# Six readiness classes for the token tiles, two token tiles in place of four summed on TensorE

**Profile.** The page is one execution under the profiler, slowest core; times in us unless marked ns, Lnnn a source line. Parts: engine busy times, 40 slices in busy tenths (PEclk is TensorE's granted clock), DMA queues, the critical chain, the costliest instruction groups (busy, mean ns, idle before and its releaser), DMA issues.

```text
span 458.5 us, 9080 instructions; the slowest of 8 cores (446.7 to 458.5 us)
## 1 busy us (share of the span) xinstructions
PE 424.3 (93%) x2581; PEld 219.5 (48%) x2581; DVE 264.8 (58%) x565; ACT 243.4 (53%) x389; POOL 145.9 (32%) x204
## 2 busy tenths in 40 slices
PE   8679999999999999999999699879999999999990
PEld 3235555555555555555554454434444455545430
DVE  0237767767768676677884624722231314999973
ACT  1135454455436665665547763435445454778676
POOL 8993000000051010111325115254444445475110
PEclk9889999999999999999999999999999999999996
DMA  7999999999299996976899889143334238797777
GB/s 86 160 154 170 169 157 155 188 163 165 48 141 214 209 199 165 172 111 90 125 155 216 217 279 244 69 139 111 122 104 121 93 120 245 213 311 226 250 251 299
DMA packets 33628, 78.23 MB, mean 171 GB/s; under 512 B 5412, under 2 KB 7460, under 8 KB 33584
## 3 DMA queue, kind: packets, MB, share of 16 engines
q0 software_dynamic: 23424, 48.29, 57.9%
q1 hardware_dynamic: 10160, 29.38, 20.1%
HBM read 85.80 MB, written 24.38 MB: 240 GB/s over the span
## 4 chain that ended last, share of the span: by engine, by line
PE 56%; DVE 16%; DMA 9%; ACT 7%; issue 6%; another core or an unknown queue 3%; POOL 2%; DVEq 0%; ACTq 0%; POOLq 0%; SPq 0%
PE psP L400 32%; PE pr L526 12%; PE psY L423 8%; DMA W<-xh 5%; DVE z L980 2%; DVE bns L739 2%; DVE z L978 2%; DMA xr<-xt 2%; DVE bns L740 2%; PE psX L488 2%; DVE X L980 1%; DMA gb<-y_d 1%; DVE X L978 1%; ACT X L1150 1%
## 5 line engine op out<-in xcount | busy, mean ns | idle before, releaser
L400 PE MATMUL psP<-W 128*128 128x384 bf16 (+1 forms) x960 | 172.5, 340 | 7.3 <-DMA W<-xh 6.5
L526 PE MATMUL pr<-W,xsT 128*128 x624 | 144.5, 382 | 5.8 <-issue 4.1
L400 PEld LDWEIGHTS psP<-W 128*128 128x128 bf16 x960 | 93.3, 98 | 81.9 <-issue 13.5
L526 PEld LDWEIGHTS pr<-W,xsT 128*128 128x128 bf16 x624 | 59.3, 98 | 77.7 <-issue 16.7
L285 POOL DMA_DIRECT2D W<-we x64 | 34.4, 687 | 178.8 <-PE psP L400 178.6
L1179 ACT CAST yb<-pr 128x1024 bf16<-128x1024 f32 x39 | 39.4, 1010 | 70.1 <-PE pr L526 45.8
L1130 ACT ACTIVATE th<-psP 128x384 f32<-128x384 f32 (+1 forms) x40 | 20.4, 510 | 88.4 <-PE psP L400 88.4
L314 POOL DMA_INDIRECT y_d<-yb,ri x37 | 41.5, 1121 | 77.0 <-ACT yb L1179 58.4
L305 POOL DMA_INDIRECT xg<-x_d,gi x39 | 41.4, 1061 | 31.0 <-PE psX L488 14.5
L1173 ACT COPY xsT<-psX 128x1024 bf16<-128x1024 bf16 x39 | 39.6, 1016 | 7.4 <-remote 6.1
L423 PE MATMUL psY<-wob,X 128*128 128x512 bf16 x176 | 39.8, 379 | 0.0
(11 more groups left out here) (217 smaller groups left out, 390.9 us busy)
## 6 DMA issues: line engine op xcount, KB each, us to landing
W<-we POOLq DMA_DIRECT2D x64, 256.0 KB, 20.0
xr<-xt SPq DMA_DIRECT2D x16, 512.0 KB, 9.7
W<-wp POOLq DMA_DIRECT2D x24, 256.0 KB, 29.7
x_d<-X SPq DMA_DIRECT2D x16, 256.0 KB, 7.4
gb<-y_d SPq DMA_DIRECT2D x8, 512.0 KB
out<-z SPq DMA_DIRECT2D x7, 512.0 KB, 7.1
W<-xh POOLq DMA_DIRECT2D x16, 192.0 KB, 38.5
out<-X SPq DMA_DIRECT2D x5, 512.0 KB, 5.9
```

The costliest lines, as they stand in the source:

```text
L400: ins = t.matmul(psP[n % 4][:, 0:CHUNKS[c][1] * 128], wcol(ec, kind, dc), xcol(c, dc), start=(dc == 0), stop=(dc == DC - 1))
L526: ins = t.matmul(ps[:, h * 512:(h + 1) * 512], xsT[j % NX][:, dc * 128:(dc + 1) * 128], W[dc][:, bass.ds(col + 512 if h else col, 512)], s ...
```

**Starting point.**

| what | value |
|---|---|
| median of the timed runs | 454.68 us (451.98 to 455.9) |
| the profiled execution, its own time | 460.06 us |
| its span on the slowest core (core 7) | 458.5 us |
| spans of the eight cores | 446.7 to 458.5 us, clock 0.975 to 0.984 |
| PE / DVE / ACT / POOL busy | 93% / 58% / 53% / 32% |
| expert matmuls (L526) | x624, 144.5 us busy |
| add of one half of a bias tile (L706, X<-psB,X) | x12, 692 ns each; 52.8 us of idle time before them, ended by PE psR L560 |
| small tensor-tensor steps of the slot arithmetic (L706, 128x16) | 0.17 to 0.18 us each, one every 0.28 us |

**Computes.**

```python
k, v, r = x @ Wk.T, x @ Wv.T, sigmoid(x @ Wr.T)
# scan over tokens: wkv = state + exp(time_first) * k*v ; state = decay * state + k*v
x = layernorm(x + (r * wkv) @ Wo.T)
p = softmax(x @ W_router.T + b_router)          # top 2 of 8 kept, not renormalised
x = layernorm(x + sum_e p[e] * (x @ W_experts[e].T + b_experts[e]))
```

**Change tried.** The slot order gets six classes (token tiles 0-3, 4-7, 8-9, 10-11, 12-13, 14-15), ready after 16, 23, 27, 31, 35 and 39 slot tiles. VectorE combines 14 token tiles, TensorE sums tiles 14 and 15. The bias matmuls, now 14, stand two slot tiles later, and VectorE's combines stand between its bias adds. The slot arithmetic of both groups is longer, with an exchange of places (`move`) around slot tile 9.

```diff
-TC = 12
+TC = 14
-ATILES = 23
-CTILES = 31
+CUTS = (4, 8, 10, 12, 14, 16)
+READY = {0: 16, 4: 23, 8: 27, 10: 31, 12: 35}
-ORDER = (13, 12, 14, 15)
+ORDER = (14, 15)
-FINALS = {27: 0, 29: 2, 32: 4, 34: 6}
+FINALS = {20: (0, 0), 21: (0, 1), 23: (2, 0), 24: (2, 1), 27: (4, 0), 28: (4, 1), 30: (6, 0), 31: (6, 1),
+          32: (8, 0), 33: (8, 1), 35: (10, 0), 36: (10, 1)}
...
@@ gpsimd @@
-            for i in ORDER:
-                g.dma_start(out=W[i - TC][:, 0:2048], in_=rows(i)).then_inc(d_gt[i - TC], 16)
+            g.wait_ge(pe_tr, NT)
+            for k in range(2):
+                g.dma_start(out=gplace(TC, k), in_=rows(TC)[:, k * 1024:(k + 1) * 1024]).then_inc(d_gt[0], 16)
+            g.wait_ge(z_done, 12)
+            g.dma_start(out=gb[2][:, :], in_=rows(TC + 1)).then_inc(d_gt[1], 16)
...
@@ tensor, after slot tile j @@
-                if j in (8, 17):
-                    gtr((j - 8) // 9)
-                if 9 <= j < 17:
-                    bias(j - 9)
-                if 18 <= j < 18 + TC - 8:
-                    bias(j - 10)
-                if j == 23:
+                if j in (8, 19):
+                    gtr((j - 8) // 11)
+                if j == 10:
                     gates_of()
+                if 11 <= j < 19:
+                    bias(j - 11)
+                if 20 <= j < 20 + TC - 8:
+                    bias(j - 12)
...
@@ vector, slots of the first eight token tiles, part 1 @@
-                    step(tt(et(rcb), rk, per_exp(segs), ALU.is_ge))
-                    step(tt(et(rcb), et(rcb), per_exp(delt), ALU.mult))
-                    step(tt(et(rca), rk, per_exp(cbeg), ALU.add))
-                    step(tt(rca[:, 0:n], rca[:, 0:n], rcb[:, 0:n], ALU.add))
-                    pairs(grp, rca)
+                    step(tt(et(rca), rk, per_exp(cbeg), ALU.add))
+                    for k in range(3):
+                        step(tt(et(rcb), rk, per_exp(cbeg, SA + k * 8), ALU.is_ge))
+                        step(tt(et(rcb), et(rcb), per_exp(cend, SA + k * 8), ALU.mult))
+                        step(tt(rca[:, 0:n], rca[:, 0:n], rcb[:, 0:n], ALU.add))
...
@@ vector, order of the work @@
-            slots(0, (0,))
+            slots0(0)
             unit(NF + 11)
-            slots(0, (1,))
+            slots0(1)
             unit(NF + 12)
+            slots0(2)
             offsets(0)
...
             experts_of(0)
+            places()
             norm(14)
...
-            for i in range(TC):
-                bias(i)
             v.wait_ge(pe_gs, 1)
             v.tensor_copy(out=gslot[:], in_=psR[:, 0:2]).then_inc(gs_done, 1)
-            for i in range(TC):
+            for i in range(8):
+                bias(i)
+            for i in range(3):
                 combine(i)
-                if 2 <= i < 6:
-                    diagonals(TC + i - 2)
-                if i == 7:
+            bias(8)
+            combine(3)
+            for i in range(9, 13):
+                bias(i)
+            combine(4)
+            bias(13)
+            for i in range(5, TC):
+                combine(i)
+                if i in (6, 7):
+                    diagonals(TC + i - 6)
+                if i == 11:
                     picks()
...
@@ sync @@
             def load(i):
-                if i in (0, TA):
+                if i in READY:
                     for k in range(3):
-                        sy.wait_ge(d_ys[k], 16 * len(range(k, ATILES if i == 0 else CTILES, 3)))
+                        sy.wait_ge(d_ys[k], 16 * len(range(k, READY[i], 3)))
```

More of the change, by code:

```diff
@@ L37 @@
 NT = 39
-ATILES = 23
-CTILES = 31
-HI = ((0, ATILES), (EARLY, NT - EARLY))
+CUTS = (4, 8, 10, 12, 14, 16)
+NA = CUTS.index(TA) + 1
+NB = len(CUTS) - NA
+SA, SB = 8 * (NA + 2), 8 * NB
+READY = {0: 16, 4: 23, 8: 27, 10: 31, 12: 35}
+HI = ((0, READY[4]), (EARLY, NT - EARLY))
 NG = 4
@@ L90, in build_nc @@
         sum_q = osb("sum_q", [128, 128], BF16)
-        one16 = osb("one16", [128, 16], BF16)
+        one32 = osb("one32", [128, 32], BF16)
+        wexp = osb("wexp", [128, SA + SB], BF16)
         wrt_sb = osb("wrt_sb", [128, DC * NE], BF16)
@@ L100, in build_nc @@
         eidx = osb("eidx", [128, NE])
-        kthr = osb("kthr", [128, 32])
         jidx = osb("jidx", [128, NT + 1], BF16)
@@ L126, in build_nc @@
         rf = osb("rf", [128, 2 * TT])
[L127 to L133, removed]
+        cntA, cntT = osb("cntA", [128, NE]), osb("cntT", [128, SB])
+        segs, cend, cbeg = osb("segs", [128, SA + SB]), osb("cend", [128, SA + SB]), osb("cbeg", [128, SA + SB])
+        ceT = osb("ceT", [128, 8 * len(CUTS)])
+        delt, offs = osb("delt", [128, SB]), osb("offs", [128, SB + 8])
+        tec, move = osb("tec", [128, 2]), osb("move", [128, 8])
         te = osb("te", [128, 2], I32)
@@ L143, in build_nc @@
         den = osb("den", [128, TT])
-        tbase, away = osb("tbase", [128, 8]), osb("away", [128, 8])
-        early, gslot = osb("early", [128, 8]), osb("gslot", [128, 2])
+        tbase, away = osb("tbase", [128, 4]), osb("away", [128, 4])
+        early, gslot = osb("early", [128, 4]), osb("gslot", [128, 2])
         gdA, gdB = osb("gdA", [128, 8 * TA], BF16), osb("gdB", [128, 8 * TB], BF16)
@@ L167, in build_nc @@
         with ExitStack() as ph2:
-            rcd = osb("rcd", [128, 16 * TB], F32, ph2)
+            rcd = osb("rcd", [128, NB * 8 * TB], F32, ph2)
         z = [osb(f"z{i}", [128, 1024]) for i in range(3)]
@@ L250, in half @@
                 return (psB, psR)[h][:, :]
-            return pr[(2, 0, 1)[i - TC - 1]][:, h * 512:(h + 1) * 512]
+            return pr[2][:, h * 512:(h + 1) * 512]
         def gplace(i, k):
-            if i < TC:
-                return gb[i % 3][:, k * 1024:(k + 1) * 1024]
-            return W[i - TC][:, k * 1024:(k + 1) * 1024]
+            if i == TC:
+                return xg[k][:, :]
+            return gb[2 if i > TC else i % 3][:, k * 1024:(k + 1) * 1024]
         def zplace(i):
@@ L264, in zplace @@
                 return X1[:, (i - 2) * 1024:i * 1024].bitcast(F32)
-            return z[(0, 1, None, 2, None, 0, None, 1, None, 2, None, 0)[i]][:, :]
+            return z[(0, 1, None, 2, None, 0, None, 1, None, 2, None, 0, None, 1)[i]][:, :]
         def rows(i):
@@ L332, in _ @@
             g.iota(eidx[:], [[1, NE]], base=-64, channel_multiplier=0, allow_small_or_imprecise_dtypes=True)
[L333 to L334 removed]
             g.iota(klo[:], [[1, 128]], base=0, channel_multiplier=0, allow_small_or_imprecise_dtypes=True)
             g.iota(tk128[:], [[128, 2 * TT]], base=0, channel_multiplier=0, allow_small_or_imprecise_dtypes=True)
[L337 removed]
+            g.iota(tbase[:], [[1, 2], [0, 2]], base=TC, channel_multiplier=0, allow_small_or_imprecise_dtypes=True)
             g.iota(pcol[:], [[1, 1]], base=1, channel_multiplier=1, allow_small_or_imprecise_dtypes=True)
@@ L461, in rank @@
                 t.matmul(psR[:, o:o + n], sum_q[:], incb[:, 0:n], start=False, stop=True)
[L462 to L466, removed]
+                cuts = (CUTS[:NA], CUTS[NA:])[grp]
+                own = [c - (0, TA)[grp] for c in cuts]
+                t.matmul(psR[:, o + n:o + n + 8 * len(own)], sum_q[:],
+                         bass.AP(incb, own[0] - 1, [[8 * TA, 128], [own[1] - own[0], len(own)], [nt, 8]]),
                          start=True, stop=True).then_inc(pe_rank, 1)
@@ L555, in bias @@
                     t.wait_ge(d_bex, 16)
-                    t.wait_ge(inv_ev, 2)
+                    t.wait_ge(gs_done, 2)
                 else:
@@ L566, in gates_of @@
                 t.wait_ge(gs_done, 1)
-                t.wait_ge(bia_done, TC)
+                t.wait_ge(inv_ev, 2)
                 for q in range(2 * TB):
@@ L576, in total @@
                 if i == TC:
-                    t.wait_ge(gs_done, 2)
-                elif i == TC + 1:
+                    t.wait_ge(bia_done, TC)
+                else:
                     t.wait_ge(xsT_ev, NT)
-                else:
-                    t.wait_ge(yb_ev, NT - 3 + i - TC)
                 for h in range(2):
@@ L599, in finish @@
                 t.wait_ge(dg_done, TT - TC)
-                t.wait_ge(d_gt[i - TC], 16)
+                t.wait_ge(d_gt[i - TC], 32 if i == TC else 16)
                 for k in range(2):
@@ L814, in ranks, with whole @@
             def ranks(grp):
-                n = (TA, TB)[grp] * 8 + (8, 16)[grp]
+                n = (TA, TB)[grp] * 8 + (8 * NA, SB)[grp]
                 v.wait_ge(pe_rank, grp + 1)
                 v.tensor_copy(out=rcc[:, 0:n], in_=psR[:, 128:128 + n]).then_inc(rk_ev, 1)
-            def slots(grp, parts=(0, 1)):
-                nt, et, te_, per_tile, per_exp = views(grp)
+            def whole(o, i, up):
+                step(ts(o, i, (127.0 if up else -127.0) / 256, ALU.add, MAGIC, ALU.add))
+                step(ts(o, o, -MAGIC, ALU.add))
@@ L822, in slots, with slots0 @@
+            def slots0(part):
+                nt, et, te_, per_tile, per_exp = views(0)
```

(180 more changed lines are left out.)

2 lines of the change are left out of this document (removed).

**Forecast.** TensorE was taken to bound the kernel up to the last slot tile, with a 22 us tail behind; -10 for the tail, +7 on TensorE and +1.5 for first-group arithmetic gave about -1.5 us: 453.2 us, range 446 to 461.

**Outcome.** Slower: a run takes 1.6% more time than it did.

The changed kernel is slower. Its median is 467.12 us (four runs, 462.53 to 511.45) against 455.29 us for the kernel before on the same chip. One of the four had a die at a lower granted clock (0.84 to 0.89) and one, the profiled one, had two late cores, so ratios, medians called "of the counted runs" and mean spans leave such runs out. The ratio is 1.0157, 95% interval 1.0086 to 1.0227, and the median of the counted runs is 462.4 us.

What follows compares the result with a forecast made beforehand.

Steps and rivals of the forecast that it cites:

- The tail: After the last expert matmul: two token tiles fewer to sum and normalise, tail 12 us instead of 22, 10 us saved.
- The wait at bias 9: Among the slot tiles: TensorE waits 4 us for bias add 8, behind three combines, and 1.3 us at the next.
- The two further bias matmuls and the second group's arithmetic: On TensorE: two more bias matmuls cost 1 us, the longer slot arithmetic of the second group 0.75 us.
- The first group's arithmetic: In slices with VectorE 80% busy: 5.8 us extra, with `places` ahead of the last norms, may cost TensorE 1.5 us.
- The strongest case for slower: From slot tile 20 on: ScalarE stands still in `final2` waiting for combines, holding evictions and TensorE: 461 us; chance 0.28.

**Why the prediction was wrong.**

The kernel before was predicted to go from 454.68 to 453.2 us, within 1%; it became 1.6% slower (interval 0.9% to 2.3%), and the 462.4 us of the counted runs lie above the range of 446 to 461. The main causes of the outcome are two delays that VectorE puts on TensorE, 5.4 and 4.6 us of mean span, each shown by a run; together they outweigh a real gain of 7.0 us at the end.

Two terms of the prediction's sum failed. The longer slot arithmetic of the first group was put at 1.5 us and cost 4.6; the gain at the end was put at 10 us and was 7.0. These are 6.1 of the 7.2 us between the forecast change of -1.5 us and the 5.7 us measured on the mean span.

- **The tail: right in kind, 3 us too large.** The prediction took the time behind the last expert matmul from 22 to 12 us, for two moments (about 1.85 us each) and two normalisations (about 2.2 us each) less, and VectorE no longer behind. The four come to 8.1 us even if none overlaps. Measured over the eight cores that tail went from 22.0 to 15.0 us, and on core 7 from 22.2 to 14.1. After the change the load of `y_d` for token tiles 12 and 13 is a new bound: VectorE waits 3.6 us for it on core 7 (3.6 to 9.6 us on the eight), and the chain that ends last goes through it. VectorE ends its last combine near 445 us, not at 438. (From 357 us on, fourteen combines of 4.6 us and six bias adds of 1.3 us would end near 429; what fills the rest up to 438 the prediction did not say.)
- **The wait at bias 9: right in place and length, its price right by luck.** The prediction said that TensorE would stand about 4 us at bias 9, because VectorE does three combines ahead of bias add 8, and 1.3 us at the next one, 5.3 us in all. It stood 3.6 us at bias 9 and not at all at the next. What the prediction left out is that the granted clock falls to half behind such a wait: the next slot tile took 6.0 us for 3.6. With the bias adds put ahead of the combines, so that TensorE never waits for one, the mean span fell from 456.6 to 451.2 us: the wait costs 5.4 us in all. The wait that did not come made up for the clock that was not thought of.
- **The two further bias matmuls and the second group's arithmetic: about right.** The two matmuls were put at 1 us; a bias matmul pair and its gap take some 0.6 us (4.5 against 3.9 us between transposes). From VectorE's copy of the second group's ranks to its read of the finished one-hot sums core 0 takes 13.0 us before and 13.6 after, where 0.75 us had been added in the prediction.
- **The first group's arithmetic: the step that failed by most for its size.** The prediction had its length about right (5.8 us; from the copy of the group's ranks to its one-hots VectorE's own steps for it take 6.0 us more than before), and priced it at 1.5 us, since VectorE was only 80% busy there and TensorE would mostly run on. TensorE did not run on. From 205 us to the first expert matmul it waited 4.2 us for VectorE, in the mean of the cores, where it had waited 0.4, and it spent 3.2 us at the half clock instead of 0.4. The first expert matmul came 4.7 us later. The kernel before with only 17 idle VectorE steps added, 5.6 us together, waited 3.8 us for VectorE there, started its slot tiles 5.1 us later and had a mean span 4.6 us longer. With the same arithmetic spread over more projection units the projections ended 3.8 us earlier, but 4.0 us of waits for VectorE were left, most of them now behind the projections, and nothing was won (457.6 us). The length on VectorE is shown to be the cause; the way is argued from the waits. GpSimd's first gathers, for whose table the arithmetic must be done, came 4.9 us later as well, and no run shows whether they would have held the start up had TensorE not waited.
- **The strongest case for slower was another one.** The prediction saw it in ScalarE standing still in `final2`. On core 7 those waits add up to 1.8 us over the slot tiles, and TensorE waited for ScalarE there for at most 0.6 us on six cores, 1.2 and 2.1 us on the late cores 2 and 3; the kernel became slower by VectorE's delays without them.

The sum with the measured terms: +4.7 for the start, +8.7 among the slot tiles, -7.0 for the tail, 6.4 us in the profiled executions and 5.7 us over the counted runs. Of the 8.7 us the order of the bias adds explains 5.4, two more bias matmuls 1, and the extra idle time of cores 2 and 3 in that execution 2.6. The kernel without a wait for a bias add takes 170.5 us for its slot tiles against 169.3 before, 1.2 us more. In means of runs the parts are 5.4 and 4.6 for the two delays, 1 and 0.6 for the added work and -7.0 for the tail, 4.6 of the 5.7 us; the last 1 us is open. Differences of 1 or 2 us between single executions are not resolved, since the idle time named "issue" differs from core to core by more.

**What to carry to other kernels.**

A wait in a dense TensorE stretch can cost its length and slow matmuls behind it: here 3.6 us became 6.0, while behind 0.8 to 1.3 us of idle time the clock stayed at full on six cores of eight. So when work moves forward on a helper engine, put the small adds that free TensorE's only PSUM buffer for the next bias ahead of the long work, in the order in which TensorE will ask for them. And small dependent VectorE steps are not hidden because the engine has 20% idle time: look for what TensorE needs from VectorE next, there and in the units behind it. If TensorE has nothing else to do until then, the steps cost nearly their full length, 4.6 of 5.6 us for the 17 idle steps here, and spreading them only moves the wait.

**What the runs showed of the hardware.**

With bias adds 8 to 10 put between the first combines, a wait of TensorE of only 0.19 us for VectorE was followed on each of the eight cores by 0.8 to 1.3 us of idle TensorE ahead of the next slot tile, and on two of them by 3.4 us at half clock. With bias add 9 moved ahead of one more combine both were gone at that place, though 0.3 to 0.7 us of idle time came two slot tiles later, behind a bias matmul that had only 0.02 us of idle time before it. What the idle time consists of no run shows.

Small VectorE instructions depend far more on the waits between them than on their size. Where each waits for the one before, the 128x16 steps of 0.17 us start 0.28 us apart and the 128x64 steps of 0.23 us start 0.33 us apart; three that don't wait start 0.07 to 0.08 us apart (VectorE's timeline of the changed kernel, core 7):

```profile
212.62 0.17 DVE L701 TENSOR_SCALAR ceT<-ceT 128x16 f32<-128x16 f32 x1
212.90 0.17 DVE L702 TENSOR_SCALAR cbeg<-rcc 128x8 f32<-128x8 f32 x1
...
213.46 0.17 DVE L705 TENSOR_TENSOR cbeg<-ceT,cbeg 128x8 f32<-128x8 f32 x1
213.73 0.17 DVE L836 COPY segs<-cbeg 128x8 f32<-128x8 f32 x1
213.81 0.16 DVE L705 TENSOR_TENSOR segs<-cbeg 128x8 f32<-128x8 f32 x1
213.88 0.16 DVE L705 TENSOR_TENSOR segs<-ceT,cbeg 128x8 f32<-128x8 f32 x1
...
219.95 0.23 DVE L705 TENSOR_TENSOR rcb<-rcc,cbeg 128x64 f32<-128x64 f32 x1
220.28 0.23 DVE L705 TENSOR_TENSOR rcb<-rcb,cend 128x64 f32<-128x64 f32 x1
```

The Trainium skill, page "VectorE: DVE Perf Modes", section on the TRN2 errata, says that an instruction reading SBUF pays a fixed cost whatever its size; eight times the elements, 0.23 us for 64 columns against 0.17 us for 8, agree with that.
